# A graph attention layer with residual norm: sources of the first steps gathered apart, ten gather places, and another order of products and ratios at the end

**Trace summary.** One profiled execution on the slowest core, in us unless ns is written; L12 is line 12 of the kernel. 1 busy time (PEld: TensorE's weight loads), 2 busy tenths in 40 slices (PEclk: granted clock), 3 DMA queues, 4 the chain that ended last, 5 costly groups with the idle time before them and its releaser, 6 DMA issues.

```text
span 1173.7 us, 35805 instructions
## 1 busy us (share of the span) xinstructions
PE 1093.5 (93%) x9256; PEld 882.5 (75%) x9359; DVE 1081.0 (92%) x1466; ACT 951.0 (81%) x2396; POOL 849.3 (72%) x879
## 2 busy tenths in 40 slices
PE   5779999999999999999999999999999999999975
PEld 4647777777777777777777777777777777777763
DVE  5549999999999999999999999999999999999978
ACT  2548888888888888888888888888888888888885
POOL 5477777777777777777777777777777777777462
PEclk9889999999999999999999999999999999999998
DMA  8677666666666666666666666666666666666513
GB/s 212 229 208 200 186 184 184 188 184 187 185 185 185 186 188 182 185 186 182 187 185 185 185 188 183 188 182 186 185 186 185 189 183 183 186 185 187 154 51 109
DMA packets 220973, 213.51 MB, mean 182 GB/s; under 512 B 32765, under 2 KB 193796, under 8 KB 220682
## 3 DMA queue, kind: packets, MB, share of 16 engines
q0 software_dynamic: 40320, 109.96, 33.3%
q1 hardware_dynamic: 180005, 100.86, 31.1%
q10 hardware_dynamic: 461, 0.40, 0.1%
HBM read 200.39 MB, written 11.47 MB: 181 GB/s over the span
## 4 chain that ended last, share of the span: by engine, by line
PE 82%; issue 6%; ACT 5%; DVE 3%; DMA 2%; SPq 1%; POOL 1%; ACTq 0%; DVEq 0%; POOLq 0%
PE ps_w L592 32%; PE ps_u L564 14%; PE ps_u L568 11%; PE ps_sT L538 8%; PE ps_z L557 7%; PE ps_q L549 7%; PE ps_q L580 2%; ACT acc L708 1%; DVE stats L965 1%; DMA acc<-x_in 1%; ACT onehotT L690 1%; POOL attr L373 1%; ACT right L639 1%; DMA attr<-chunk_rows,chunk_at 1%; ACT acc L711 1%
## 5 line engine op out<-in xcount | busy, mean ns | idle before, releaser
L392 POOL DMA_INDIRECT xg<-gather_rows,srcT x832 | 796.3, 957 | 265.7 <-issue 252.5
L592 PE MATMUL ps_w<-onehot,ex 128*128 128x128 f32 x3328 | 422.1, 280 | 13.8 <-ACT acc L711 4.2
L592 PEld LDWEIGHTS ps_w<-onehot,ex 128*128 128x128 f32 x3328 | 388.7, 192 | 42.3 <-issue 42.3
L904 DVE TENSOR_TENSOR_SCAN ps_F<-line,B,ps_sT 128x512 f32<-128x512 bf16 x208 | 265.9, 1278 | 2.0 <-DMA line<-step_lines 1.3
L915 DVE TENSOR_TENSOR_SCAN B<-line,ps_F 128x512 f32<-128x512 bf16 x208 | 250.6, 1205 | 0.0
L568 PEld LDWEIGHTS ps_u<-right,onehotT 128*128 128x128 bf16 x2496 | 157.9, 98 | 120.4 <-issue 120.1
L564 PE MATMUL ps_u<-xg,ident 128*128 128x512 f32 x416 | 215.2, 599 | 3.8 <-issue 3.8
L704 ACT ACTIVATE onehot<-ps_q,ones 128x512 f32<-128x512 f32 x208 | 143.1, 688 | 80.0 <-PE ps_q L549 78.9
L928 DVE TENSOR_TENSOR ex<-ps_z,xg 128x512 f32<-128x512 f32 x208 | 143.8, 691 | 34.3 <-ACT ps_z L685 28.6
L568 PE MATMUL ps_u<-right,onehotT 128*128 x2496 | 174.7, 219 | 0.0
L708 ACT ACTIVATE acc<-ps_w 128x768 f32 x208 | 167.0, 803 | 0.2
(11 more groups left out here) (183 smaller groups left out, 824.8 us busy)
## 6 DMA issues: line engine op xcount, KB each, us to landing
attr<-edge_attr_in SPq DMA_DIRECT2D x832, 64.0 KB
line<-step_lines SPq DMA_DIRECT2D x208, 128.0 KB
xg<-gather_rows,srcT POOLq DMA_INDIRECT x832
gather_rows<-acc SPq DMA_DIRECT2D x12, 512.0 KB, 7.7
edge<-step_lines SPq DMA_DIRECT2D x202, 4.0 KB
acc<-x_in SPq DMA_DIRECT2D x6, 448.0 KB, 7.7
xg<-x_in SPq DMA_DIRECT2D x6, 448.0 KB, 3.8
out<-attr SPq DMA_DIRECT2D x6, 448.0 KB, 3.0
```

The source lines that it names most:

```text
L392: pool.indirect_dma_start(out=xg[:, k % SLOTS, i, :], out_offset=None, in_=rows_dram, in_offset=bass.IndirectOffsetOnAxis(ap=srcT[:, k * W ...
L592: last = nc.tensor.matmul(columns, ex[:, (k - 1) % 2, c, i, :], onehot[:, (k - 1) % 3, i, :], start=(i == 0), stop=(i == WIDE - 1), skip_g ...
L904: V.tensor_tensor_scan(ps_F[:, :], line[:, k % LINES, 0:GE], ps_sT[:, :], B[:, (k - 1) % 3, GE - 1:GE], ALU.add, ALU.max).then_inc(F_ok, 1)
```

**Timings so far.**

| what | value |
|---|---|
| time, median of 3 runs | 1165.71 us (1164.97 to 1173.2) |
| profiled execution, its own time | 1175.64 us |
| its span | 1173.7 us |
| TensorE busy | 1093.5 us (93%) |
| VectorE busy | 1081.0 us (92%) |
| ScalarE busy | 951.0 us (81%) |
| GpSimd busy | 849.3 us (72%) |
| mean granted TensorE clock | 0.986 |
| TensorE in the chain that ended last | 82% |

**Reference program.**

```
hl = x @ Wl.T + bl                      # x: 6250 x 128
hr = x @ Wr.T + br
s = (hl[src] + hr[dst]) * alpha         # 100000 edges, sorted by dst; alpha: 100000 x 128
s = where(s >= 0, s, 0.2 * s)
e = exp(s - segment_max(s, dst)[dst])
att = e / segment_sum(e, dst)[dst]
y = segment_sum(x[src] * att, dst)
out = layernorm(x + y)                  # over the 128 columns
```

**Change tried.** The first four steps' sources are gathered and turned on a path of their own, and their four gathers take rows of x alone, before `gather_rows` is written. TensorE transposes these x rows, VectorE copies them to the other half of their place, and the steps' `ps_u` is filled by a product of them with the left weights and by the sum of the biases. The positions of the chunks are found before two left groups instead of after them, two groups of the right table come before the sources' transposes, and VectorE instead of ScalarE converts the sources. Two lines are fetched before the larger store of lines. `xg` has ten places and gathers wait for u of eight steps ago. Reciprocals are taken from step 198 on, the first product waits for a late step, each further product waits for the ratio before it, and three ratios stand in the bodies of steps 205 to 207. Mean and variance move to PSUM. The core of the diff:

```diff
@@ -27,12 +27,13 @@
...
     ROW = 2 * D
-    SLOTS = 8
+    SLOTS = 10
     ATTRS = 5
...
     FIRST = 6
-    LEAD = 5
+    LEAD = 8
+    AHEAD = 4
     FRONT = 16
@@ -40,20 +41,23 @@
...
     CW = 2 * P + 1
+    RUN = P - 1
     CH = 7
     QUAD = 4
-    EARLY = 3
     SHARED = 8
...
-    RECIP = [STEPS - 7, STEPS - 5, STEPS - 4, STEPS - 3, STEPS - 2, STEPS - 1, STEPS]
+    RECIP = [STEPS - 10, STEPS - 8, STEPS - 6, STEPS - 5, STEPS - 3, STEPS - 1, STEPS]
+    RATIO = [STEPS - 3, STEPS - 2, STEPS - 1]
     READY = [(CH * (c + 1) + CHUNKS - 2) // WIDE for c in range(CH)]
...
+    assert PR <= SHORT and PR % 8 == 0
@@ -146,8 +150,10 @@
...
         prev_dst = dst_rows[:, :, 0]
-        src_f = xg_f[0:PR, 2048:3072].rearrange("p (t e) -> p t e", t=8)
-        lines = xg_f[0:PR, 5120:5120 + 5 * GE].bitcast(bf16).rearrange("p (s h e) -> p s h e", s=2, h=5)
+        src_f = xg_f[0:PR, 5120:6144].rearrange("p (t e) -> p t e", t=8)
+        early_i = xg_f[0:PR, 6144:6144 + RUN].bitcast(i32)
+        early_f = xg_f[0:PR, 6272:6272 + P]
+        lines = xg_f[0:PR, 7680:7680 + 5 * GE].bitcast(bf16).rearrange("p (s h e) -> p s h e", s=2, h=5)
         diff = onehot[0:PR, 0:2, :, :].rearrange("p a i n -> p (a i) n")
@@ -296,14 +308,17 @@
...
             attr_of(1)
+            sp.wait_ge(lines_out, 16)
+            line_of(0)
+            line_of(1)
             sp.dma_start(line_dram[2 * FRONT:STEPS].rearrange("(p s) c -> p (s c)", s=2),
...
             attr_of(2)
-            sp.wait_ge(lines_out, 16)
             for k in range(STEPS):
...
                     sp.wait_ge(more_out, 16)
-                line_of(k)
+                if k >= 2:
+                    line_of(k)
                 if FIRST <= k + 4 < STEPS:
@@ -311,7 +326,7 @@
...
                 b0, b1 = c * CH, min((c + 1) * CH, BLOCKS - 1)
-                sp.wait_ge(msg_ok, STEPS - SLOTS + 1 + c)
+                sp.wait_ge(msg_ok, STEPS - (STEPS - 1 - c) % SLOTS)
                 if c == CH - 1:
@@ -367,19 +382,30 @@
...
+            pool.wait_ge(at_ok, 1)
+            pool.indirect_dma_start(
+                out=early_i, out_offset=None, in_=src[0:E // RUN * RUN].rearrange("(r e) -> r e", e=RUN),
+                in_offset=bass.IndirectOffsetOnAxis(ap=chunk_at[:, 8:9], axis=0),
+            ).then_inc(early_in, 16)
             pool.wait_ge(chunks_out, 96)
-            pool.wait_ge(at_ok, 1)
             for t in range(8):
...
+            pool.wait_ge(early_ok, 1)
+            for k in range(AHEAD):
+                for i in range(WIDE):
+                    pool.indirect_dma_start(
+                        out=xg[:, k, i, 0:D], out_offset=None, in_=x,
+                        in_offset=bass.IndirectOffsetOnAxis(ap=srcT[:, k * WIDE + i:k * WIDE + i + 1], axis=0),
+                    ).then_inc(rows_in[k], 16)
             pool.wait_ge(src_sb, 2)
...
                 pool.wait_ge(rows_out[q], 16)
-            for k in range(STEPS):
-                if k == 5:
+            for k in range(AHEAD, STEPS):
+                if k == 7:
                     pool.wait_ge(lines_out, 16)
@@ -397,6 +423,10 @@
...
                 pool.wait_ge(recip_ok, c + 1)
+                if c == 0:
+                    pool.wait_ge(s_ok, RATIO[0] + 1)
+                else:
+                    pool.wait_ge(ratio_ok, c)
                 G.tensor_tensor(acc[:, 1, cols], acc[:, 1, cols], recip[:, cols], ALU.mult).then_inc(near_ok, 1)
@@ -469,29 +500,50 @@
...
+            def ahead(k):
+                pe.wait_ge(rows_in[k], 64)
+                for i in range(WIDE):
+                    last = nc.tensor.transpose(ps_ahead[k][:, i * P:(i + 1) * P], xg[:, k, i, 0:D], ident[:, :])
+                last.then_inc(ahead_ps, 1)
...
                 left(q)
+                if q == 1:
+                    pe.wait_ge(hits_ok, 8)
+                    for t in range(8):
+                        nc.tensor.matmul(ps_col[0:PR, t:t + 1], hits[:, 1, :].rearrange("p (a t) -> p t a", t=8)[:, t, :],
+                                         ones_b[0:CR, 0:1], start=(t == 0), stop=False, skip_group_check=True)
+                    nc.tensor.matmul(ps_col[0:PR, 8:9], hits[:, 1, 0:PR],
+                                     ones_b[0:CR, 0:1], start=False, stop=True, skip_group_check=True).then_inc(col_ps, 1)
                 if q + 2 < QUADS:
                     flip(q + 2)
-                if q == 2:
-                    pe.wait_ge(hits_ok, 8)
-                    for t in range(8):
-                        last = nc.tensor.matmul(ps_col[0:PR, t:t + 1], hits[:, 1, t * PR:(t + 1) * PR], ones_b[0:CR, 0:1],
-                                                start=(t == 0), stop=(t == 7), skip_group_check=True)
-                    last.then_inc(col_ps, 1)
+                if q == 8:
+                    pe.wait_ge(early_sb, 2)
+                    nc.tensor.transpose(ps_early, early_f, ident[0:PR, 0:PR]).then_inc(early_ps, 1)
             pe.wait_ge(xT_sb, QUADS)
+            pe.wait_ge(node_ok, 3)
+            rights(0)
+            rights(1)
             pe.wait_ge(srcf_ok, 1)
...
             across(src_f, 4, ps_t[1])
-            pe.wait_ge(node_ok, 3)
-            rights(0)
-            rights(1)
             for t in range(2, QUADS + 2):
                 rights(t)
+                if t == 7:
+                    pe.wait_ge(left_ok, QUADS)
+                    ahead(0)
+                if t == 9:
+                    ahead(1)
+                if t == 12:
+                    pe.wait_ge(src_sb, 2)
+                    ahead(2)
+            ahead(3)
             pe.wait_ge(left_ok, QUADS)
@@ -561,7 +613,13 @@
...
                     pe.wait_ge(rows_in[j], 64 * ((k + 3) // SLOTS + 1))
-                    nc.tensor.matmul(u[:, :], ident[:, :], xg[:, j, :, D:ROW], start=True, stop=False)
+                    if k + 3 < AHEAD:
+                        pe.wait_ge(ahead_sb, k + 4)
+                        nc.tensor.matmul(u[:, :], ident[:, :], both[:, :, :].broadcast_to([P, WIDE, D]), start=True, stop=False)
+                        for i in range(WIDE):
+                            nc.tensor.matmul(u[:, i * D:(i + 1) * D], xg[:, j, i, D:ROW], wT[:, 0:D], start=False, stop=False)
+                    else:
+                        nc.tensor.matmul(u[:, :], ident[:, :], xg[:, j, :, D:ROW], start=True, stop=False)
                     pe.wait_ge(ohT_ok, k + 4)
@@ -652,8 +710,6 @@
...
                 turned(q)
-            act.wait_ge(pair_in, 128)
-            nc.scalar.activation(src_f, pair_i[:, :, 0:P], ACT.Copy).then_inc(srcf_ok, 1)
             for t in range(6):
@@ -813,13 +870,13 @@
...
                                            in1=hits[:, (j - 1) % 2, :], op0=ALU.is_ge, op1=ALU.add).then_inc(hits_ok, 1)
-                if j in (3, 6):
-                    left(j // 4)
+            left(0)
+            chunk, first128, own = chunk9[:, 0:8], row(3), row(4)
+            dve.wait_ge(col_ps, 1)
+            chained(V.tensor_scalar(chunk9[:, :], ps_col[0:PR, :], -1.0, None, ALU.add))
+            V.tensor_copy(chunk_at[:, :], chunk9[:, :]).then_inc(at_ok, 1)
+            left(1)
             left(2)
-            chunk, first128, own = row(2), row(3), row(4)
-            dve.wait_ge(col_ps, 1)
-            chained(V.tensor_scalar(chunk, ps_col[0:PR, :], -1.0, None, ALU.add))
-            V.tensor_copy(chunk_at[:, :], chunk).then_inc(at_ok, 1)
             V.tensor_tensor(row(5), eight_f[0:PR, :], chunk, ALU.subtract)
@@ -837,19 +894,26 @@
...
                     V.memset(step_pe[32:33, STEPS:STEPS + 4, 0:4], 0).then_inc(zero_ok, 1)
+                if q == 6:
+                    dve.wait_ge(early_in, 16)
+                    V.tensor_copy(early_f[:, 0:RUN], early_i).then_inc(early_sb, 1)
+                if q == 8:
+                    dve.wait_ge(early_ps, 1)
+                    V.tensor_copy(srcT[:, 0:PR], ps_early).then_inc(early_ok, 1)
             chained(V.memset(lines[:, :, 4, :], 0.0))
...
             dve.wait_ge(pair_in, 128)
+            V.tensor_copy(src_f, pair_i[:, :, 0:P]).then_inc(srcf_ok, 1)
             V.tensor_copy(row(8), pair_i[:, :, P])
...
                 dve.wait_ge(t_ps, 1 + h)
-                V.tensor_copy(srcT[:, :].rearrange("e (p t) -> e p t", t=8)[:, :, 4 * h:4 * h + 4],
-                              ps_t[h][:, 0:4 * PR].rearrange("e (t p) -> e p t", t=4)).then_inc(src_sb, 1)
+                V.tensor_copy(srcT[:, :].rearrange("e (p t) -> e p t", t=8)[:, PR // 8:PR, 4 * h:4 * h + 4],
+                              ps_t[h][:, 0:4 * PR].rearrange("e (t p) -> e p t", t=4)[:, PR // 8:PR, :]).then_inc(src_sb, 1)
             V.tensor_tensor(row(10), dst_f[:, :, 0], row(8), ALU.not_equal)
@@ -873,13 +937,23 @@
...
+            def turned(k):
+                dve.wait_ge(ahead_ps, k + 1)
+                V.tensor_copy(xg[:, k, :, D:ROW], ps_ahead[k][:, :].rearrange("p (i e) -> p i e", i=WIDE)).then_inc(ahead_sb, 1)
+            turned(0)
             dve.wait_ge(high_ok, 2)
```

(15 more changed lines are left out.)

**Predicted.** TensorE was taken to hold the loop between start and last steps. Start gaining 0 to 3 us, middle nothing and end 0 to 1 us summed to about 2 us less: 1163.5 us, 8 in 10 between 1157 and 1169.

**Outcome.** About level: a run takes 0.32% less time than it did.

The kernel after took 1163.92 us (median of 42 runs, 1162.45 to 1167.31) and the kernel before 1166.92 us (42 runs, 1164.53 to 1175.43). The medians lie 3.0 us apart; the ratio is 0.9968, interval 0.9958 to 0.9978, so a gain of 0.3%. Nine of the 42 runs of before took 1172 to 1175.5 us, and none of after. The span of the profiled run went from 1173.7 to 1166.2 us.

What follows compares the result with a forecast made beforehand.

Steps and rivals of the forecast that it cites:

- three terms: Start, middle and end of the kernel: 0 to 3 us gained, nothing released, and 0 to 1 us better.
- no change over 1%: Whole kernel: a time within 1% of before, given a chance of 0.87.
- the margin that it gave: Middle steps: four GpSimd gathers take 5.02 us against a step of about 5.05 us.
- TensorE holds the 200 middle steps: Middle of the loop: TensorE sets the pace and the gathers' matmul never waits there.
- earlier gathers, ten places and the longer lead release nothing there: Middle 200 steps: gathers that start earlier, more places and a longer lead find nothing to release.
- the right table end 4 to 5 us earlier: Start: two groups drawn forward and chunk positions taken earlier bring the tables' end 4 to 5 us forward.
- 2 us for sixteen new transposes: Start: the new TensorE transposes take back about 2 us of the tables' earlier end.
- The second term: Start, u(0) and u(1): four more products (1.84 us) and a bias product (2.04 us) each, about 4 us for both.
- the low clock at the first u: Start: the first u's new products priced at low clock; about 4 us for two u's with the clock half recovered.
- the later products spare the scans about 1 us: End: products no longer slow the loop's scans, worth about 1 us.
- spread reciprocals cost ScalarE the same: End: reciprocals spread over earlier steps cost ScalarE no more than before.
- product and ratio in turns cost little: End: they alternate, 4.2 us GpSimd and 1 us VectorE per chunk; three or four products still fall into closing chunks.

Runs made afterwards that it cites:

- other trace of before: The kernel before, unchanged, traced a third time as the typical trace; this run took 1167.35 us.
- second trace of after: The kernel after, unchanged, run again on the same chip as the other kernels; the traced run took 1164.09 us, the median was 1164.61 us.
- first trace of before: The profiled run of the kernel before, unchanged; it took 1175.64 us.
- first trace of after: The profiled run of the kernel after, unchanged; it took 1168.04 us.

**Why the time was right and two of its three terms were not.**

The time forecast was 1163.5 us, within 1157 to 1169, with no change over 1% as the likeliest case. Measured were 1163.92 us and a ratio of 0.9968. That the time came so close is luck. By a trace of each kernel from one series (before 1167.35 us, after 1164.09 us, the second trace of each that is compared above), the start gained 7.2 us where 0 to 3 were forecast, and the end lost 4.2 us where a gain of 0 to 1 us was forecast, so that two errors of 4 to 5 us cancelled. The forecast also started from a median of three runs of before, 1165.71 us, and 42 runs have 1166.92. The main cause of the measured gain of 3.0 us is that the right table is finished earlier at the start (its last piece at 59.89 us instead of 66.83 in these two traces), less what the new end costs.

**The middle: right, though without the margin that it gave.** The forecast said that TensorE holds the 200 middle steps, with four gathers of GpSimd at 5.02 us against a step of about 5.05 us, so that earlier gathers, ten places and the longer lead release nothing there. The step was 5.000 us in that trace of before and 4.998 us in that of after. With the sources' own path left out, and the gathers starting 14.5 us later, it was 4.999 us. But the margin is not there. The row that the forecast used has gaps of 0.305 us, which make 5.04 us of four gathers, the step of that trace. In the other trace of before, from 200 to 1000 us, four gathers take 5.00 us, and so does the step:

```profile
L392 POOL DMA_INDIRECT xg<-gather_rows,srcT x641 | 606.0, 945 | 195.3 <-issue 168.8 <-DVE ex L928 26.5
```

That the gathers did not hold the loop of the kernel after is seen in its first trace: from the 21st to the 196th step they came every 5.020 us and the scans every 5.002 us.

**The start: the main cause of the gain, and undersized.** The forecast let the right table end 4 to 5 us earlier, less 2 us for sixteen new transposes. In that pair of traces it ended 7 us earlier: TensorE's last piece started at 59.89 us instead of 66.83, with twelve of the transposes ahead of it. Without the own path of the first sources it started at 58.44 us, so the transposes took 1.5 us. The chunk positions were ready at 21.16 us instead of 25.72, the fetched chunks 2.8 us earlier (39.69 instead of 42.50), and the two groups of the right table that were drawn forward ran in the time in which TensorE had been idle for 6.58 us, at 1.06 us each instead of 1.95 and 1.86 us.

The second term was the new work in the first two u's, priced by rows of the kernel before at the low clock, 1.84 and 2.04 us, in sum about 4 us. The bias product should not have been in it: it takes the place of the wide product of the gathered rows, which the kernel before has there too, so only the four products with the weights are new in each u. The second trace of after has these at 1.05 us each time, at a granted clock of 1.00 between 60 and 75 us, where the kernel before had 0.80. But it is the exception: in five traces of kernels with these products, those of the first u took 1.05, 1.68 and three times 1.91 us, at granted clocks of 0.77 to 1.00, and those of the second u 1.05 us always, so 2.1 to 3.0 us for the two. From the first u to the first transposes of a step these kernels needed 7.0 to 8.3 us, and with the own path left out 6.3 us, so the new work cost 0.7 to 2.0 us there and not 4. The forecast expected the low clock at the first u, and four of the five traces have it there, wholly or in part. Per the Trainium skill, page "TensorE: Matmul & The Clock Gate", section "What's actually happening", TensorE runs at 1.2 GHz when it has been idle and at 2.4 GHz when busy. By that rule, the trace agrees for the groups of the right table: after the idle 6.58 us one took 1.95 us, without an idle time before it 1.06 us, and from 45 to 60 us the granted clock was 0.88 in the kernel before and 1.00 in that after.

The size of the start's gain is not certain to the microsecond. Three traces of before have their first scan at 75.42, 78.71 and 78.81 us, and the five of kernels with the whole new start at 71.36 to 72.83 us. Traces of one series give 3.3 and 4.1 us (75.42 against 72.12 and 71.37), those of the other 7.2 and 7.4 (78.71 against 71.52 and 71.36); even the earliest of before against the latest of after leaves 2.6 us. By the lower figures the start gained 0.3 to 1.1 us more than the forecast's 3 us, by the higher ones over 4 us more.

The gain is not due to what gives the change its name. Without the own gather of the first sources, its transposes and its products, the kernel took 1162.22 us, ratio 0.9972 (0.9955 to 0.9989), and the first scan came at 69.66 us, 1.7 to 3.2 us earlier than in the five traces that have them. What is left of the new start is the order: positions of the chunks first, two groups of the right table before the sources, VectorE's conversion of the sources in place of ScalarE's, and two lines fetched early, for which the first scan of before had waited 0.8 to 2.2 us. No run took these apart.

**The end: the wrong sign.** The forecast said that the later products spare the scans about 1 us, that earlier reciprocals cost ScalarE the same, and that product and ratio in turns cost little. With the end of before put back into the kernel after, it took 1158.99 us, ratio 0.9951 (0.9938 to 0.9964), and the stretch from the 196th scan on fell from 116.0 to 110.8 us: the new end costs 5.2 us. Against the kernel before it loses 4.2 us there, of which 3.5 us lie ahead of the last scan (67.5 us from the 196th to the last, instead of 64.0).

The failed step is "spread reciprocals cost ScalarE the same". They cost the same each, 1.03 and 0.95 us, but VectorE then waits for ScalarE, and the step in which they stand grows from 5.0 to 6.7 us. The first one in the second trace of after, with the scans of VectorE on either side of it:

```profile
1071.05 1.28 DVE L978 TENSOR_TENSOR_SCAN ps_F<-line,B,ps_sT 128x512 f32<-128x512 bf16 x1
1073.32 1.03 ACT L784 ACTIVATE right<-acc,tiny 128x896 f32<-128x896 f32 x1
1074.38 0.95 ACT L786 ACTIVATE right<-right 128x896 f32<-128x896 f32 x1
1076.52 0.69 DVE L1003 TENSOR_TENSOR ex<-ps_z,xg 128x512 f32<-128x512 f32 x1 [1.72 <-ACT ps_z L741]
1077.73 1.28 DVE L978 TENSOR_TENSOR_SCAN ps_F<-line,B,ps_sT 128x512 f32<-128x512 bf16 x1
```

No product and no ratio has begun there. The kernel before has three reciprocals ahead of the last scan, in steps of 6.69, 6.81 and 5.27 us. The kernel after has four, in steps of 6.68, 6.76, 7.04 and 6.55 us; the last of these and the next, of 5.83 us, also hold a ratio of 1.08 us between a lrelu and a backward scan. What the steps take over 5.0 us each adds up to 4.0 us before and to 7.5 us after. How much of the difference is the fourth reciprocal's and how much the ratios' is read from these steps only, since no run moved the one without the other.

Behind the last scan the moved ratios bring nothing back: it took 48.6 us to the end instead of 47.9. GpSimd waits there for each ratio and VectorE for each product. GpSimd stood idle for 10.01 us in one trace and for 6.98 us in the other before its fifth pair of products, and VectorE then waited 1.95, 1.41 and 1.40 us for products. From the first closing chunk to the last ratio it took 18.6 us instead of 17.0. With the turns left out, the part behind the last scan took 47.1 us, so the turns cost 1.5 us of it.

The conflict that the turns avoid is real. Without them, and all else of the new end kept, the 196th to the last scan took 72.4 us instead of 67.5 and the kernel 1167.24 us, since an operation of 0.67 us on VectorE took 2.55 us beside a product. The Trainium skill, page "SBUF — State Buffer", section "Who interferes with whom", says that a VectorE instruction with two inputs in SBUF contends with a GpSimd instruction that reads SBUF. The trace agrees for the lrelu (`s<-v`, the operation of 0.67 us) and the ratio, which have two such inputs. The old end suffers it as well: its three ratios took 7.13 us instead of 3 times 1.08. It is still faster. These ratios stand behind the last scan, in front of the last multiplication of x, where VectorE in the kernel after waited 3.46 us for ScalarE in any case. With the old end the first closing chunk starts 77.9 us after the 196th scan, in the kernel after 80.7 us.

**What stays open.** With the lead taken back to five steps the median was 1166.24 us (ratio 1.0002, 0.9987 to 1.0017), with the lead, the ten places and the mean in PSUM alone on the kernel before 1165.69 us (0.9986, 0.9972 to 0.9999). That points to 1 to 4 us for the lead, with up to 0.7 us of the second figure from the mean in PSUM, yet the traces of both kernels show the step and the stages of their neighbours. The first trace of before lost 7 us evenly over the middle, with gathers and scans both at 5.037 us a step, and no other trace showed that step again. Its gathers took 954 ns each instead of 945, but they ended 16.8 us ahead of the multiplication by alpha all through, and the kernel without the own path kept its step with 8.7 us; and TensorE's u waited for nothing in it; so late rows are not the reason. Its cause was not found, and with it what the lead does to the median.

**What to carry to other kernels.**

Of new matmuls, count only those that the old code does not have in the same place, and price them at both clocks: the same four products took 1.05 us or 1.91 us here, from trace to trace. Work that is due anyway is best drawn into a stretch in which its engine waits. Extra work of an engine whose result the next engine waits for in every step can cost the step nearly its whole length (1.7 us for 2.0 us of reciprocals), so as little of it as possible should stand ahead of the last step. A strict alternation of two engines in a tail should be checked for the first turn that is bound to a late place, here a ratio that stood behind the whole loop. Where a change has parts at both ends of a kernel, time each part alone: the new start was worth 3 to 7 us here, the new end cost 5, and the part that gives the change its name gave nothing.

**What the runs showed of the hardware.**

- The start of one and the same kernel differed by 3.3 us between runs (first scan at 75.42 and 78.71 us), with a different clock at the first u: the same wide product took 1.10 us in the one and 2.04 us in the other, and the granted clock from 60 to 75 us was 0.89 and 0.80. In three traces with the new start TensorE waited 3.08 us before its first u, and the wide product after that wait took 1.10, 1.51 and 2.04 us.
- A GpSimd product of 2.08 us stretches VectorE operations with two SBUF inputs from 0.67 to 2.55 us and from 1.08 to 2.96 us, and itself goes from 2.08 to 2.9 us when VectorE is ahead of it. The shift, which read mean and scale in SBUF, took 2.04 us beside a product in the kernel before; with the mean in PSUM it took 0.15 us beside one (1131.48 us in the kernel after with the old end, amid a product from 1130.56 to 1133.50 us).
- Gathers of GpSimd come every 1.25 us, 5.00 us a step, and the loop's step is 5.00 us as well. The distance from the end of a step's gathers to its multiplication by alpha stayed within 0.8 us from the 11th to the 196th step in all traces but one: at 8.5 to 9.0 us without the own path of the first sources, at 14.8 to 17.3 us with the start of before or with a lead of five steps, and at 21.0 to 23.0 us with the early gathers and a lead of eight. Only in the first trace of after it shrank, from 22.7 to 19.0 us.
